# GpSimd waits for the second batch's n2l, then makes w2l of expert 0 and w1l of expert 2

### Which function is being tuned?

```python
x = x + xattn(layernorm(x), ctx, ctx)          # scores scaled by column, softmax
res = layernorm(x)                             # input of the block
n = layer_norm(res, g1, be1)
x2 = res + n + (n @ mix_w + mix_b)
n = layer_norm(x2, g2, be2)                    # "n2" in the kernel, 512 tokens x 128
probs = softmax(n @ router_w)                  # 8 experts, the best two kept as weights
h = silu(einsum('td,edf->tef', n, w1) + b1)    # all 8 experts, F = 512
y = einsum('tef,efd->ted', h, w2) + b2
out = x + x2 + einsum('te,ted->td', combine, y)  # x: after the attention
```

### What does the change do?

Ahead of the low parts of the weights, GpSimd waits until VectorE has written n2l of the second batch. The low part of expert 0's second weights is then made first, and that of expert 2's first weights after it. The same instructions run on every engine, and no other engine's list is changed.

```diff
             rstd1_of(2)
             rstd2_of(3)
             rstd2_of(2)
+
+            pool.wait_ge(n2l_ready[1], 1)
+            second_low(0)
             first_low(2)
-            second_low(0)
             residual(0)
             shifted(1)
             second_low(1)
```

### What does the profiler show before the change?

One profiled execution on the slowest core, in us unless ns is written; L12 is line 12 of the kernel. 1 busy time (PEld: TensorE's weight loads), 2 busy tenths in 40 slices (PEclk: granted clock), 3 DMA queues, 4 the chain that ended last, 5 costly groups with the idle time before them and its releaser, 6 DMA issues.

```text
span 73.1 us, 1241 instructions
## 1 busy us (share of the span) xinstructions
PE 67.5 (92%) x354; PEld 52.6 (72%) x355; DVE 53.7 (73%) x172; ACT 51.5 (71%) x107; POOL 38.9 (53%) x47
## 2 busy tenths in 40 slices
PE   5999999998786899999999999999999999999950
PEld 2256457997454898778788888878887778889940
DVE  1378889899999629999775768999994496606560
ACT  3446599898583589999998599998788878330000
POOL 5433624882949775089995790009959024770000
PEclk9999999999999999999999999999999999999999
DMA  0876699999940000000006998100000000000022
GB/s 2 247 191 172 140 332 320 312 338 338 334 138 5 0 0 0 0 0 0 0 18 159 306 188 306 45 4 0 0 0 0 0 0 0 0 9 0 0 74 70
DMA packets 9266, 7.40 MB, mean 101 GB/s; under 512 B 728, under 2 KB 7340, under 8 KB 9260
## 3 DMA queue, kind: packets, MB, share of 16 engines
q1 hardware_dynamic: 8444, 6.93, 32.5%
q10 hardware_dynamic: 816, 0.39, 1.8%
HBM read 7.04 MB, written 0.28 MB: 100 GB/s over the span
## 4 chain that ended last, share of the span: by engine, by line
PE 73%; DVE 11%; SPq 5%; POOL 3%; issue 3%; DMA 3%; DVEq 0%
PE bank L1094 18%; PE bank L1091 18%; PE bank L1090 18%; PE bank L1024 5%; PE bank L1133 5%; PE bank L1000 4%; POOL rstd L348 3%; DMA const_rows<-in_L_ffn_be_dram 3%; DVE qn L758 2%; DVE x L715 1%; PE bank L1077 1%; PE bank L1083 1%; PE bank L1045 1%; SPq L287 1%; PE bank L1078 1%
## 5 line engine op out<-in xcount | busy, mean ns | idle before, releaser
L839 DVE TENSOR_TENSOR hidl<-bank,hidh 128x512 fp32r<-128x512 f32 x28 | 19.0, 686 | 5.6 <-ACT hidh L525 5.4
L518 ACT ACTIVATE bank<-bank,const_cols 128x512 f32<-128x512 f32 x28 | 19.3, 699 | 3.1 <-PE bank L1094 2.5
L525 ACT CAST hidh<-bank 128x512 fp32r<-128x512 f32 x27 | 16.8, 634 | 0.0
L367 POOL TENSOR_TENSOR w1l<-w1s,w1h 128x512 fp32r<-128x512 f32 x8 | 10.4, 1306 | 6.8 <-DVE w1h L614 4.6
L426 POOL TENSOR_TENSOR pT<-pT 128x512 f32<-128x512 f32 x5 | 6.5, 1302 | 11.0 <-DVE pT L850 10.8
L1091 PE MATMUL bank<-hidh,w2l 128*128 128x512 f32 x28 | 11.2, 399 | 0.0
L1090 PE MATMUL bank<-hidh,w2h 128*128 128x512 f32 x28 | 11.2, 399 | 0.0
L1094 PE MATMUL bank<-hidl,w2h 128*128 128x512 f32 x28 | 11.2, 399 | 0.0
L1094 PE MATMUL bank<-n2l,w1h 128*128 128x512 f32 x27 | 10.7, 397 | 0.0
L1091 PE MATMUL bank<-n2h,w1l 128*128 128x512 f32 x27 | 10.7, 396 | 0.0
L1090 PE MATMUL bank<-n2h,w1h 128*128 128x512 f32 x27 | 10.7, 395 | 0.0
(11 more groups left out here) (136 smaller groups left out, 125.2 us busy)
## 6 DMA issues: line engine op xcount, KB each, us to landing
w1s<-in_L_ffn_w_dram SPq DMA_DIRECT2D x8, 256.0 KB, 5.2
w2s<-in_L_ffn_w_dram SPq DMA_DIRECT2D x8, 256.0 KB, 5.5
weight_all<-weight_rows SPq DMA_DIRECT2D x7, 256.0 KB, 5.5
kv<-in_ctx_dram ACTq DMA_DIRECT2D x1, 256.0 KB, 3.0
xs<-in_x_dram SPq DMA_DIRECT2D x2, 128.0 KB, 3.2
kv<-in_ctx_dram SPq DMA_DIRECT2D x1, 256.0 KB, 3.8
out_dram<-result SPq DMA_DIRECT2D x2, 64.0 KB, 1.5
out_dram<-result ACTq DMA_DIRECT2D x2, 64.0 KB, 1.6
```

Of the source, the lines that this page charges most:

```text
L367: nc.gpsimd.tensor_tensor(w1l[:, e], w1s[:, e], w1h[:, e].bitcast(F32), ALU.subtract).then_inc(w1l_ready, 1)
L518: nc.scalar.activation(activated(n), chunk_ps(n)[:], ACT.Silu, bias=const_cols[:, n:n + 1]).then_inc(hid_ready, 1)
L525: nc.scalar.copy(hidh[:, n % H_BUFS], activated(n)).then_inc(hidh_ready, 1)
L839: nc.vector.tensor_tensor(hidl[:, n % H_BUFS], activated(n), hidh[:, n % H_BUFS].bitcast(F32), ALU.subtract).then_inc(hidl_ready, 1)
```

### How long did it take before?

| | |
|---|---|
| median of 3 runs | 74.97 us (74.91 to 76.77) |
| profiled execution | 74.96 us, span of the records 73.1 us |
| TensorE matmul busy | 67.5 us (92% of the span) |
| VectorE, ScalarE, GpSimd busy | 53.7, 51.5, 38.9 us |
| TensorE in 22.30 to 24.10 us | 0.93 us busy of 1.80 |
| first product that reads w2l (L1091) | starts at 29.75 us |
| first product that reads expert 2's w1l (L1091) | starts at 31.16 us |

### Did it help?

The kernel now needs 1.5% less time.

The changed kernel takes 73.92 us (73.84 to 75.60, 4 runs) against 74.94 us of the kernel before beside it: 1.02 us less, ratio 0.9846 with a 95% interval of 0.9809 to 0.9882. The profiled execution took 73.86 us, with a span of 72.1 us.

What follows compares the result with a forecast made beforehand. TensorE was taken to bound the kernel. A gain of about 0.97 us, less up to some 0.35 us given back, left 0.6 to 0.97 us: 74.97 - 0.77 = 74.2 us, range 73.8 to 74.8 us.

Steps and rivals of the forecast that it cites:

- the sum of the prediction: Whole kernel: VectorE's shortened instruction and its knock-on, less what is given back, make a gain of 0.6 to 0.97 us.
- first mechanism: Second batch's last make_u2 on VectorE: GpSimd and VectorE shut each other out of SBUF; GpSimd idle there saves 1.04 us.
- The forecast of that instruction: VectorE's last make_u2 of the second batch shrinks from 1381 to 343 ns; turning, n2h and n2l follow about 0.97 us sooner.
- The new wait held up no reader: GpSimd's two delayed subtractions end near 27.2 us, well ahead of the first products reading them, so the wait costs nothing.
- The give-back: VectorE's copy of wanted, shut out by GpSimd's next w2l, delays hidl of chunk 4; some 0.35 us lost at project(4).
- The way to the other side: Hidden stage: several VectorE instructions shut out in turn, over 1 us in all, TensorE losing more than it won; about 75.3 us.

### Why the sum of the prediction missed, though its first mechanism held

**The main cause of the measured outcome** is that GpSimd no longer works while VectorE makes the second batch's last normalised tile (make_u2). Before, that instruction took 1381 ns, its end (23.98 us) falling within 0.1 us of the end (23.89 us) of a GpSimd subtraction that began beside it; in the kernel after it takes 342 ns. The change gained 1.02 us (74.94 to 73.92 us). With an old idle wait taken out, so that GpSimd had as many instructions as before, it still gained 0.61 us (74.38 against 74.99 us), which agrees with the trace, where the last result is made 0.67 us sooner.

**The forecast of that instruction held.** It was to shrink by 1.04 us and did: 1381 to 342 ns. The Trainium skill, page "SBUF — State Buffer", section "Who interferes with whom", says that a VectorE tensor_scalar in a mode with two ports and a GpSimd operation take a shared pair of SBUF ports in turn, each for its whole length, and that the order of issue decides who is blocked. The trace agrees on the blocking, with VectorE's end at 23.98 us just behind GpSimd's at 23.89. On the order it cannot decide here: the recorded starts are 22.60 us for VectorE, which was the one held, and 22.62 us for GpSimd. That ports of SBUF are what the two engines share is the statement of the Trainium skill; the runs show only that one engine's work holds up the other's.

**The order of the two low parts was given no share of the gain, and the runs leave it little.** The wait without the swap took 73.78 us against 75.05 of the kernel before; the swap without the wait took 74.88 us, with make_u2 still at 1292 ns.

**The new wait held up no reader,** as forecast: GpSimd idled 2.16 us until the second batch's n2l was written, and w2l and w1l were finished at 27.3 us, ahead of their first readers at 28.86 and 30.26 us.

**The give-back came as forecast, a little smaller.** It was to come from a small VectorE copy of router values that would fall beside GpSimd's next subtraction. That copy, moved from 29.61 to 28.72 us, fell into GpSimd's next subtraction and took 0.90 us in place of 0.17. VectorE was thrown back almost onto its old times, and TensorE stalled ahead of the fifth chunk's second product: 0.23 us, where 0.35 us was said. VectorE was not wholly back on its old times but 0.17 us ahead of them. With GpSimd released 1.6 us sooner, right behind make_u2, the copy took 0.17 us again, TensorE did not stall, and the kernel took 73.56 us against 75.05. The way to the other side, a collision that spreads over several VectorE instructions until TensorE loses more than it won, did not come: TensorE's lead of 0.67 us held to the end of its work.

**The step that failed** is the end of the program. The sum, a gain of 0.6 to 0.97 us centred on 0.77 (74.2 us), counted the work alone and put the change of the program's end at nothing, without a reason. It measured a third of a microsecond: from the end of the last result to the end of the span it was 2.30 us in the kernel before and 1.97 us in the changed one. The wait is one more instruction on GpSimd. With it, the last packet of GpSimd's instruction queue comes before the work ends (65.83 us) and not 0.6 us behind the last record (73.67 us), and GpSimd's two last semaphore instructions stand 0.1 us apart and not 0.4 us. One idle wait added to the kernel before, with no work moved, took 74.67 us against 74.99, 0.32 us less; taking an idle wait out of the changed kernel brought the late packet back, and 0.4 us of the gain went with it (0.61 in place of 1.02 us). Schedule 0.67 and end 0.33 make the 1.0 us of the two spans.

The schedule's 0.67 us lies inside the 0.6 to 0.97 us of the sum; the whole gain of 1.02 us lies beyond it. That the time still fell inside the stated range (73.8 to 74.8 us), 0.28 us below the value given, is luck: the range reached 0.2 us below the sum's own lowest time of 74.0 us, and no term stood behind that margin.

The Trainium skill, page "Runtime: NRT & Kernel Launch", section "Instruction fetch mechanics", says that each engine's code is fetched in blocks through a DMA queue while it runs and that crossing a block's boundary is mostly hidden. The traces agree for the kernels whose last packet came before the work ended, and not for the others: in the three kernels where it came behind the last record, the stretch behind the last result took 2.30 to 2.31 us, and in the other five 1.96 to 1.98 us. What the earlier packets cost, no run here shows.

What stays open is why one instruction more makes the last packet come early, and how the late packet and the 0.3 us hang together: by the profile's clock the packet starts only behind the last record, so the last semaphore instruction did not wait for its arrival. That the extra instruction shortens the end is shown in five kernels with it and three without, but no run placed the boundary itself.

### What carries over to other kernels?

Look for an instruction whose longest duration is far from its siblings' of the same shape, and for an instruction of the neighbouring engine that ends with it: here a wait that only held GpSimd back for one such instruction was worth 0.6 us. Then lay the moved series of GpSimd over VectorE's list once more, small copies included, since the collision moves with it: of the waits that kept the instruction free, the one that ended soonest had the lowest median (73.56 against 73.78 us), though their intervals overlap. Before a difference of some tenths is put down to the work, compare the time of the last result with the end of the span: here the stretch between them changed by 0.33 us with one instruction more, and no work moved.

### What was not expected of the hardware?

- One instruction more on GpSimd, waiting for nothing, made the program 0.32 to 0.38 us shorter (74.67 against 74.99 us; 74.50 against 74.88 us), 0.32 to 0.33 us of it behind the last result (1.97 to 1.98 us to the end of the span, where it was 2.30), together with an earlier last packet of instructions.
- A VectorE copy of 128x8 elements, 0.17 us alone, took 0.90 to 0.93 us beside a GpSimd subtraction of 1.29 us. The subtraction of 128x512 that gives hidl, and reads PSUM and SBUF, kept its 0.68 us beside one (start 30.95 us, GpSimd's w1l from 31.12 us on). With GpSimd released behind make_u2, one such subtraction took 0.69 us wholly inside a GpSimd subtraction (30.59 us on, within 30.41 to 31.71 us), and the 128x256 operation that gives n2h, and reads PSUM, kept its 0.54 us.
- The exclusion works both ways, and the recorded start does not tell who is held. In the kernel before, GpSimd's two sums of 128x128 took 1.31 us: the first, from 36.07 us on, took 0.89 us, while VectorE's cast of w1h, from 36.23 us on, kept its 0.40 us. In the changed kernel the two sums took 1.07 us, and the cast, which starts beside GpSimd's w2l there, took 0.67 us.
